# Transposing the next row tile inside the second layer of a mixture of experts

### What is the reference?

```python
x = x + gnn(layernorm(x), adj, W, b)            # deg * (x Wi + b) + adj @ (x Wj)
xn = layernorm(x)
idx = argmax(xn @ Wg + bg)                       # one expert for each token
for e in range(8):
    h = relu(xn @ W1[e] + b1[e])                 # 256 -> 512
    y = h @ W2[e] + b2[e]                        # 512 -> 256
    out = where(idx == e, y, out)
x = x + out
```

### What was edited?

For tiles in the loop, the four transposes of the next tile are issued behind the chunks 0 and 1 of the second layer and ahead of the chunks 2 and 3, where they stood ahead of all four. The wait for the expert's weights now stands ahead of the transposes. No instruction is added or left out.

```diff
             def ffn(g, e, i):
                 first_layer(g, i)
-                transpose_rows(g + 1)
                 pe.wait_ge(s_ewl, QUARTERS * (e + 1))
                 hold(pe)
-                second_layer(g, i)
+                second_layer(g, i, range(HALF_H))
+                transpose_rows(g + 1)
+                second_layer(g, i, range(HALF_H, KH))
```

### Where does the old version spend its time?

How to read it: one execution, slowest core, us unless ns; L and a number is a source line. 1 busy time by engine, 2 the same in 40 slices (tenths; PEclk the granted TensorE clock), 3 DMA queues, 4 the chain that set the end, 5 groups by cost and what they waited for, 6 DMA issues and landing times.

```text
span 440.8 us, 12121 instructions
## 1 busy us (share of the span) xinstructions
PE 415.8 (94%) x3386; PEld 401.4 (91%) x3387; DVE 321.4 (73%) x839; ACT 250.9 (57%) x607; POOL 312.5 (71%) x351
## 2 busy tenths in 40 slices
PE   9899999999999999969899899999899998999990
PEld 6699999999999999959799899999899998999990
DVE  5759888888888888887766677667567686576550
ACT  5854444444455554444667567666666755765670
POOL 6265888888888888766367667677677767667762
PEclk9999999999999999998999999999999999999997
DMA  7972444444444441244435364252252522221110
GB/s 251 347 252 98 145 145 144 145 145 146 145 145 146 145 143 51 95 151 169 144 118 187 103 217 129 80 168 96 87 172 91 177 66 102 73 79 49 46 48 4
DMA packets 40479, 57.78 MB, mean 131 GB/s; under 512 B 4734, under 2 KB 29182, under 8 KB 40448
## 3 DMA queue, kind: packets, MB, share of 16 engines
q1 hardware_dynamic: 29536, 35.22, 25.3%
q0 software_dynamic: 6624, 16.92, 10.1%
q10 hardware_dynamic: 4288, 5.25, 3.6%
HBM read 38.07 MB, written 20.62 MB: 133 GB/s over the span
## 4 chain that ended last, share of the span: by engine, by line
PE 37%; POOL 26%; issue 15%; DMA 7%; DVE 6%; POOLq 5%; SPq 1%; ACT 0%; DVEq 0%; ACTq 0%
PE ao_ps L519 12%; PE pi_ps L498 10%; PE pj_ps L498 10%; POOL res L1270 9%; POOL out L1176 7%; DMA rt<-expert_rows 5%; POOL hl_ L1265 4%; POOL tok_early L1275 3%; DVE y L993 2%; PE ao_ps L515 2%; POOL expert_rows L1219 2%; POOLq L1262 1%; DMA out<-y,tok 1%; POOLq L1270 1%; PE zt_ps L426 1%
## 5 line engine op out<-in xcount | busy, mean ns | idle before, releaser
L1176 POOL DMA_INDIRECT out<-y,tok x72 | 75.3, 1046 | 65.0 <-DVE y L993 52.8
L1219 POOL DMA_INDIRECT expert_rows<-x,slot_i x64 | 68.8, 1074 | 21.0 <-issue 16.4
L761 ACT ACTIVATE hr<-pj_ps,b_t 128x256 f32<-128x256 f32 x72 | 34.2, 475 | 74.1 <-PE pj_ps L593 72.4
L675 ACT ACTIVATE mj_h<-pj_ps,rs 128x264 fp32r<-128x264 f32 x64 | 30.7, 481 | 65.6 <-PE pj_ps L498 64.0
L971 DVE TENSOR_TENSOR hl_<-hr,hh 128x256 fp32r<-128x256 f32 x108 | 46.0, 427 | 28.2 <-ACT hh L764 25.4
L519 PE MATMUL ao_ps<-mj_h,adj_h 128*128 128x264 f32 x256 | 64.8, 284 | 0.0
L519 PE MATMUL ao_ps<-mj_l,adj_h 128*128 128x264 f32 x256 | 64.8, 284 | 0.0
L1211 POOL TENSOR_TENSOR x<-xin,mi 128x528 f32<-128x528 f32 x32 | 44.7, 1397 | 12.0 <-ACT xin L686 11.9
L519 PEld LDWEIGHTS ao_ps<-mj_l,adj_h 128*128 128x128 f32 x256 | 48.2, 188 | 0.0
L519 PEld LDWEIGHTS ao_ps<-mj_h,adj_h 128*128 128x128 f32 x256 | 48.2, 188 | 0.0
L607 PE MATMUL ao_ps<-ew_h,hh 128*128 128x256 f32 x152 | 45.5, 299 | 1.9 <-POOL hl_ L1265 1.1
(11 more groups left out here) (194 smaller groups left out, 1383.9 us busy)
## 6 DMA issues: line engine op xcount, KB each, us to landing
rt<-expert_rows SPq DMA_DIRECT2D x38, 260.0 KB
xt<-x_t SPq DMA_DIRECT2D x16, 512.0 KB, 4.7
xin<-x SPq DMA_DIRECT2D x16, 512.0 KB, 3.7
stage<-L_ffn_W ACTq DMA_DIRECT2D x10, 512.0 KB
stage<-L_ffn_W SPq DMA_DIRECT2D x6, 512.0 KB
expert_rows<-filling SPq DMA_DIRECT2D x9, 260.0 KB, 2.9
out<-y,tok POOLq DMA_INDIRECT x72
stage<-adj_t SPq DMA_DIRECT2D x2, 512.0 KB, 7.6
```

The costliest lines, as they stand in the source:

```text
L675: act.activation(mj_h[b % 2][:, t, :], pj_ps[t % 2][:, 0:GX], ACT.Identity, scale=rs1[b % 2][:, t:t + 1]).then_inc(s_mjh, 1)
L761: act.activation(hr[:, c, :], h_ps[c], ACT.Relu, bias=b1_t[:, bass.ds(e * KH + c, 1)]).then_inc(s_hr, 1)
L1176: pool.indirect_dma_start(out=out_rows, out_offset=bass.IndirectOffsetOnAxis(ap=tokens.bitcast(U32), axis=0), in_=values, in_offset=None, ...
L1219: pool.indirect_dma_start(out=rows, out_offset=bass.IndirectOffsetOnAxis(ap=slot_i[b % 2][:, t:t + 1].bitcast(U32), axis=0), in_=x1[b % X1 ...
```

### How fast was the old version?

| | before |
|---|---|
| median of 3 runs | 442.89 us (442.87 to 443.97) |
| profiled execution, its own time | 442.65 us |
| its span | 440.8 us |
| PE busy | 415.8 us (94%) |
| DVE busy | 321.4 us (73%) |
| ACT busy | 250.9 us (57%) |
| POOL busy | 312.5 us (71%) |
| mean granted TensorE clock | 0.99 |

### Did it help?

The kernel now needs 2.5% more time.

The changed kernel takes 454.86 us (median of 4 runs, 453.56 to 456.51), the kernel before beside it 443.43 us (442.87 to 444.91). The ratio is 1.0254, with a 95% interval of 1.0205 to 1.0304: slower by 2.5%, about 11 us. The profiled execution took 455.89 us, its span is 454.2 us. The same work is done in both. VectorE and GpSimd even became less busy, DVE 303.3 us (321.4 before) and POOL 298.4 (312.5). The rest of what grew is waiting.

What follows compares the result with a forecast made beforehand. The prediction took GpSimd's round, 6.45 us a tile, to set the pace, not TensorE. Delayed quarter splits added 4 x 0.5 + 20 x 0.15 = 5 us, giving 448 us, range 444 to 458.

Steps and rivals of the forecast that it cites:

- the path through the quarter: In loop tiles with a weight quarter, late transposes delay ScalarE's quarter, VectorE's split and then y, 0.5 us late.
- GpSimd's round sets the pace, TensorE does not; starting two chunks earlier buys nothing: In the expert loop GpSimd's round takes 6.45 us a tile; chunks 0 and 1 start earlier, but chunk 3 still waits.
- The transposes come 1.44 us later: In each loop tile twelve matmuls delay the transposes by 1.44 us; tiles without a quarter have room and change nothing.
- a split that fits into GpSimd's round: The delayed split, free of the residual add, fits entirely into the round; time stays at 442.5 us.
- The delayed split gets shorter, from 1.56 to 0.7 us: VectorE's quarter split, free of GpSimd's residual add, ends near 341.5; y is 0.5 us late in four tiles starting afresh.
- Tiles right behind lose only 0.15 us each: In 20 tiles with a quarter, TensorE's second layer has some 0.4 us of room, so each loses about 0.15 us.
- The low part of the transposed rows might be stretched under GpSimd's adds: Upper side: VectorE's low part slides under GpSimd's adds, 0.7 us in each of 24 tiles, giving 460 us.

### Why was the prediction wrong?

The main cause of the 11 us: the transposes, 1.4 us later in each tile, drag ScalarE's whole string of work behind them, and two things at the end of that string had no room. One is the weight quarter, whose split into a high and a low part VectorE finishes ahead of y, the sum that ends a tile; moved 1.09 us forward in ScalarE's order, with the transposes left in their new place, it gave 449.46 us in place of 454.86. The other is the issue of the load of an expert's weights, once in each of five experts, which ScalarE then did at the time when the next hidden chunk was ready; moved to where ScalarE idles, alone, it gave 451.64 us. Both moves together gave 444.85 us beside a kernel before of 443.91, although the transposes stayed inside the second layer. The prediction named the first path and not the second, and said 448 us with a range of 444 to 458; the direction and the path through the quarter held, and the measured time lies within the range, but the size did not hold: 5 us forecast, 11 measured.

- *GpSimd's round sets the pace, TensorE does not; starting two chunks earlier buys nothing.* Right where the quarter is not in the way. The four tiles of the last expert, which have no quarter, took 24.09 us together before and 24.10 after, and in both kernels y starts there 0.1 us after GpSimd's token copy is done.
- *The transposes come 1.44 us later, and the delay reaches y through ScalarE's copy, normalising and quarter, and VectorE's split.* Right. In one fourth tile of an expert the transposes start 1.37 us behind the second layer's first matmul, and y starts 0.9 us after GpSimd is done, right behind the split. The split is done later than GpSimd in 23 of the 24 tiles that have one, so the other outcome that the prediction named, a split that fits into GpSimd's round, did not come about.
- *The delayed split gets shorter, from 1.56 to 0.7 us, so that the first tile of an expert loses 0.5 us.* This step failed. The split did become short, 0.69 us in 23 of 24 tiles. But the 1.56 us was read from the fourth tile of an expert. In the first tile the split was already short before: 0.74 to 0.94 us in five of the six experts, so there was next to nothing to get back: leaving out the one in which the clock fell, the split started 1.1 to 1.4 us later behind the previous y, and those first tiles lost 0.7 to 1.1 us. In the remaining one, where the split took 1.33 us before, the first tile lost 0.24 us. In the run with only the load's issue moved, which had no such fall of the clock, the six first tiles lost 6.3 us together, 1.05 us each. The sum also had four first tiles; there are six. So this term was 2 us in the forecast and some 6 in the runs.
- *Tiles right behind lose only 0.15 us each, since the second layer has 0.4 us of room.* For the third and the fourth tiles the sum came out, 1.75 us in twelve, but as a mean of two unlike kinds: the third tiles lost nothing, the fourth 0.29 us each. No row shows the 0.4 us of room, so that match is in part luck. Wrong for the second tiles, which lost 0.6 to 1.1 us in each of the five experts whose first tile issues a load, 4.0 us together, and nothing in the last of the six, whose first tile issues none. The missed term is the two DMA issues on ScalarE's queue, about 0.4 us each in the trace and, with what stands around them, some 2 us from the quarter's start to the next activation; they were not in the sum at all. The count was off by one too: the loop has 33 tiles, not 32.
- *The low part of the transposed rows might be stretched under GpSimd's adds, and the time be 460 us.* It was not stretched: it took 0.69 us at 347.69, with GpSimd's residual add running from 347.83 to 349.12. It reads one operand from PSUM, while the split, which was stretched, reads both from SBUF. The Trainium skill, "SBUF — State Buffer", section "SBUF: two separate sides", says that of VectorE's operations those with two SBUF inputs, or in a two-port mode, compete with GpSimd for one pair of ports, as an exclusive lock; the trace agrees, 0.69 us for the one and 1.56 us before for the other.

What remains open: in the profiled execution one first tile lost 2.7 us, 1.6 us more than the same tile in the run with only the load's issue moved. TensorE's granted clock was 0.83 of full speed over the ten microseconds around it. The two runs of the changed kernel at 455.9 and 456.5 us have a mean clock of 0.98, the two at 453.6 and 453.8 us 0.987 to 0.989. An estimate from these is that such a fall is worth some 2 us and stands in half of the runs; only one of the four has a trace, so where the clock fell in the others is not shown. What brings the fall about was not tested. With both moves made 0.9 us remains beside the kernel before. In the profiled execution it stands in the first tiles: five lose 1.0 us together because their split still ends last, and the sixth loses 0.75 us to a wait of VectorE for a scatter. Whether that wait belongs to the change or to the one execution is not shown.

### What carries over to other kernels?

When an operation is moved later, follow everything that stands behind it in program order on the engines it feeds, to the end of the tile, and not only its own consumers; DMA issues count, as here ScalarE's next activation began only behind them. Before a shortened duration is put into a sum, look at the same row in every kind of tile, the first of a group above all: a mean, or one stretch in the middle, hides that the gain isn't there. And where an operation must be late, put what has a deadline (here a weight quarter that y waits for) ahead of what has none (the normalising of a tile two rounds away).

### What did the runs show of the hardware?

The sharing between VectorE and GpSimd works both ways. Before, GpSimd's token copy of 128x2 elements took 0.65 to 0.68 us in the 24 tiles in which VectorE's split ran beside it, and 0.18 to 0.20 us in the others. In the changed kernel, where the split comes after it, it took 0.18 to 0.21 us, but for the one tile in which the two still overlapped, 0.68 us. One of its tiles, in the timeline of all engines:

```profile
342.62 0.20 POOL L1276 COPY tok_early<-rt 128x2 int32 x1
...
342.81 0.69 DVE L954 TENSOR_TENSOR xt_lo<-stage,xt_hi  x1 [1.09 <-ACT xt_hi L694]
```

So GpSimd's token copy became some 0.45 us shorter after the change, and the time was still lost, because y no longer waited for GpSimd.

Issuing a DMA is cheap beside the DMA, and can still be what ends last. In the changed kernel ScalarE's loads landed 4.7 us after their issue (median), and an issue took about 0.4 us of ScalarE's queue; yet moving two such issues in each of five experts took 3 us off the kernel. The Trainium skill, "DMA: Bandwidth & Descriptors", section "Issuing engines are not separate DMA queues", calls the time of issuing usually small beside the DMA itself. The trace agrees, 0.4 against 4.7 us, and a small time still cost 3 us, because of where it stood.

TensorE's clock can fall within the loop. The windows of the changed kernel (us, busy time of each engine, then PEclk, the granted clock):

```profile
378.00:384.00 6.00, 5.33 (x43) 4.92 (x42) 3.38 (x10) 3.76 (x9) 4.16 (x5) 1.00 0.29 88
384.00:394.00 10.00, 9.12 (x65) 9.13 (x66) 3.57 (x10) 5.07 (x11) 4.14 (x6) 0.83 0.13 37
394.00:400.00 6.00, 5.52 (x45) 5.12 (x45) 3.48 (x10) 4.16 (x10) 3.97 (x5) 1.00 0.28 88
```

Inside that stretch the timeline has pairs of matmuls that start 0.43 us apart from 384.88 on, and 0.23 us apart again from 388.6: the lower level, 1.2 GHz, and the full 2.4 GHz. Ahead of the fall TensorE had issued nothing for 1.12 us, at the change of expert. It had issued nothing for 1.12 us ahead of 314.75 in the kernel before too, and there the clock stayed at its full level.
